# First routing done block by block inside the first attention, and expert rows gathered by token number

**Profile.** One profiled execution on the slowest core, in us unless ns is written; L12 is line 12 of the kernel. 1 busy time (PEld: TensorE's weight loads), 2 busy tenths in 40 slices (PEclk: granted clock), 3 DMA queues, 4 the chain that ended last, 5 costly groups with the idle time before them and its releaser, 6 DMA issues. The chain is left out here.

```text
span 994.1 us, 16366 instructions
## 1 busy us (share of the span) xinstructions
PE 806.0 (81%) x5736; PEld 698.9 (70%) x5736; DVE 591.0 (59%) x1425; ACT 465.4 (47%) x909; POOL 347.2 (35%) x347
## 2 busy tenths in 40 slices
PE   3078888887999799889952699989999833999995
PEld 2046565664637699888951589989989833999995
DVE  5535545532461356455551678788998577777773
ACT  0012444442321567666750255555555323778881
POOL 4536223120173011222243444347374430143333
PEclk8555999997895799999985799999999866999998
DMA  7169566430031699989947000001010106587863
GB/s 239 20 133 144 111 130 132 109 77 1 1 122 48 214 341 335 319 296 323 328 163 170 0 1 1 1 10 36 11 43 10 43 25 213 162 244 236 237 176 38
DMA packets 63041, 130.28 MB, mean 131 GB/s; under 512 B 13652, under 2 KB 49505, under 8 KB 53248
## 3 DMA queue, kind: packets, MB, share of 16 engines
q1 hardware_dynamic: 42480, 107.92, 32.4%
q0 software_dynamic: 20208, 20.21, 12.2%
q10 hardware_dynamic: 288, 1.31, 0.3%
HBM read 105.45 MB, written 25.80 MB: 132 GB/s over the span
## 5 line engine op out<-in xcount | busy, mean ns | idle before, releaser
L155 PE MATMUL PS<-w_high,e_hT_high 128*128 128x256 f32 x376 | 109.2, 290 | 3.7 <-DVE e_hT_low L999 3.7
L155 PE MATMUL PS<-w_low,e_hT_high 128*128 128x256 f32 x376 | 106.6, 284 | 0.0
L155 PE MATMUL PS<-w_high,e_hT_low 128*128 128x256 f32 x376 | 106.5, 283 | 0.0
L2264 POOL DMA_INDIRECT out<-keyval,e_to x24 | 49.8, 2073 | 119.2 <-DVE keyval L2317 105.2
L1764 POOL TENSOR_TENSOR rn<-ss,half_neg 128x16 f32<-128x16 f32 x16 | 46.6, 2916 | 92.5 <-DVE ss L1876 92.5
L155 PEld LDWEIGHTS PS<-w_high,e_hT_high 128*128 128x128 f32 x376 | 72.0, 192 | 4.4 <-issue 3.9
L155 PEld LDWEIGHTS PS<-w_low,e_hT_high 128*128 128x128 f32 x376 | 72.1, 192 | 0.0
L155 PEld LDWEIGHTS PS<-w_high,e_hT_low 128*128 128x128 f32 x376 | 72.1, 192 | 0.0
L985 POOL TENSOR_TENSOR e_seen<-half_neg 128x1 f32 (+1 forms) x23 | 13.9, 605 | 165.0 <-DVE e_y L1029 165.0
L559 PE MATMUL PS<-keys,q_high 128*128 128x308 f32 x128 | 53.4, 466 | 18.2 <-DVE peak L727 14.6
L2274 DVE TENSOR_TENSOR w_low<-w_sb,w_high 128x2048 fp32r<-128x2048 f32 x22 | 50.3, 2289 | 26.2 <-ACT w_high L2222 26.2
(11 more groups left out here) (297 smaller groups left out, 2385.7 us busy)
## 6 DMA issues: line engine op xcount, KB each, us to landing
w_sb<-in_e0w SPq DMA_DIRECT2D x24, 1024.0 KB, 7.2
w_sb<-in_e1w SPq DMA_DIRECT2D x23, 1024.0 KB, 5.6
e_w_other<-in_e0w SPq DMA_DIRECT2D x22, 1024.0 KB, 5.6
stack<-q_dram POOLq DMA_DIRECT2D x48, 128.0 KB, 4.9
slots<-zeros SPq DMA_DIRECT2D x6, 520.0 KB, 6.4
e_rows<-slots SPq DMA_DIRECT2D x12, 260.0 KB, 6.9
e_rows<-slots SPq DMA_DIRECT2D x23, 128.5 KB, 3.0
e_b_sb<-in_e0b SPq DMA_DIRECT2D x23, 128.0 KB, 3.6
```

What stands on the lines that cost most here:

```text
L155: ins = nc.tensor.matmul(out, left(a), right(b), start=first and n == 0, stop=last and n == 2)
L2264: nc.gpsimd.indirect_dma_start(out=k.out, out_offset=bass.IndirectOffsetOnAxis(ap=to[:, i, n:n + 1], axis=0), in_=y[:, i % Y_RING, n, :], ...
```

**Old kernel.**

| | before |
|---|---|
| median of 3 runs | 995.0 us (993.73 to 996.64) |
| profiled execution | 995.94 us, span 994.1 us |
| PE (TensorE matmul) busy | 806.0 us, 81% |
| PEld (weight load) busy | 698.9 us, 70% |
| DVE (VectorE) busy | 591.0 us, 59% |
| ACT (ScalarE) busy | 465.4 us, 47% |
| POOL (GpSimd) busy | 347.2 us, 35% |
| DMA | 130.28 MB, mean 131 GB/s |

**Reference program.**

```
x = x + attn0(layernorm(x), ctx)              # 16 heads of 16, softmax
x = x + experts0(layernorm(x))                # 8 experts of 256-1024-256, gelu, the best one per token
x = x + attn1(layernorm(x), ctx)              # 16 heads of 64; q and k to unit length, no softmax, then an MLP
x = x + experts1(layernorm(x))                # 16 experts (12 MLPs), the best two per token, with a capacity

# experts0: expert_id = argmax(x @ wr + br); y = gelu(x @ w1[e] + b1[e]) @ w2[e] + b2[e]
# attn1 has no softmax, so keys and values fold into one matrix per head ahead of the queries:
#   kv[h] = (k[h] / max(|k[h]|, 1e-12)).T @ v[h] ;  keyval = kv @ wo
```

**Change tried.** The stage `route0_stage` goes. Its projections of keys and values for the second attention move into period -2, its pair products and keyvals into period -1. The keys stay unscaled, and their norms are divided out of the values. The weights wk1, wv1 and wo1 are loaded in the context stage. Routing of block R runs in period R+2 on TensorE's spare bank M, so there is one more period (s = 9). Each expert has a fixed region of 16 blocks of slots; only token numbers are scattered, and the normalised rows are stored in token order. In the experts, a tile's token numbers are loaded and its rows gathered by an indirect DMA; the second bias is added by a matmul with a row of ones instead of a broadcast load.

```diff
 # context_stage, SyncE
                 sp.dma_start(k.wo0[:, :, :], k.ap["wo0"]).then_inc(k.w0_in, 16)
+                for to, name in ((k.wk1, "wk1"), (k.wv1, "wv1"), (k.wo1, "wo1")):
+                    sp.dma_start(to[:, :, :], k.ap[name]).then_inc(k.kv_w_in, 16)
...
 # attention0_stage, SyncE
-                for s in range(-2, BLOCKS0):
+                def store_rows(R):
+                    sp.wait_ge(rows_ready, R + 1)
+                    sp.dma_start(k.rows0[2 * R * P:(2 * R + 2) * P, :].rearrange("(t p) d -> p t d", p=P),
+                                 k.XN[:, 2 * R:2 * R + 2, :]).then_inc(rows_stored, 16)
+
+                for s in range(-2, LAST + 1):
...
+                sp.wait_ge(experts_known, 1)
+                e = expert_of_tile(k, sp, 0)
+                load_w1(k, sp, "e0", e)
+                load_w2(k, sp, "e0", e)
...
 # attention0_stage, GpSimd
+                def root_rows(R):
+                    pool.wait_ge(measured, R + 1)
+                    nc.gpsimd.tensor_tensor(k.rstd[:, 2 * R:2 * R + 2], k.rstd[:, 2 * R:2 * R + 2],
+                                            k.half_neg[:, 0:2], ALU.pow).then_inc(rooted, 1)
+
+                def scatter_rows(R):
+                    pool.wait_ge(slots_ready, R + 1)
...
+                    for t in (2 * R, 2 * R + 1):
+                        to = bass.IndirectOffsetOnAxis(ap=k.slot0[:, t:t + 1], axis=0)
+                        nc.gpsimd.indirect_dma_start(out=k.tokens0, out_offset=to,
+                                                     in_=k.small["token_no"][:, t:t + 1],
+                                                     in_offset=None).then_inc(scattered, 16)
...
 # attention0_stage, TensorE
+                def project1(n, weights, bank, waits, made):
...
+                    for q in range(2):
+                        for c in range(KC):
+                            last = nc.tensor.matmul(k.PS[0:rows, bank + q, :], k.cnT[:, c, b, a:a + rows],
+                                                    weights[:, c, q * 512:(q + 1) * 512],
+                                                    start=c == 0, stop=c == KC - 1)
+                    last.then_inc(made, 1)
...
+                def keyvalue_step(s, u):
+                    if s == -2 and u < 8:
+                        if u == 0:
+                            pe.wait_ge(k.kv_w_in, 16 * 3)
+                        if u % 2 == 0:
+                            project1(u // 2, k.wk1, BANK_S, (keys_kept, keys_squared), keys_made)
+                        else:
+                            project1(u // 2, k.wv1, BANK_O, (values_kept,), values_made)
+                    if s == -1:
+                        if u == 0:
+                            pair_product(0)
+                        for n in range(2 * u, min(2 * u + 2, BATCH * IC)):
+                            if n + 1 < BATCH * IC:
+                                pair_product(n + 1)
+                            keyval_product(n)
+
+                def turn_rows(R):
+                    pe.wait_ge(rows_ready, R + 1)
+                    pe.wait_ge(q_ready, min(BLOCKS0, R + 5))
+                    at_least(pe, slots_ready, R)
...
+                def score_rows(R):
+                    pe.wait_ge(hT_ready, R + 1)
...
+                def rank_rows(R):
+                    pe.wait_ge(chosen, R + 1)
...
+                    route = {4: turn_rows, 6: score_rows, 8: rank_rows}
...
+                        if real(s - 2) and u in route:
+                            route[u](s - 2)
+                        keyvalue_step(s, u)
...
 # attention0_stage, VectorE
+                    route = {0: measure_rows, 2: normalise_rows, 7: choose, 9: find_slots}
...
+                find_tiles()
...
 # experts0_stage, SyncE
+                def load_tokens(n, arrived):
+                    sp.dma_start(token[:, n:n + 1], k.tokens0.rearrange("(i p) a -> i p a", p=P)[
+                        bass.ds(block_of_tile(n), 1), :, :].rearrange("a p d -> p (a d)")).then_inc(arrived, 16)
...
-                    sp.dma_start(rows[:, r, :], k.slots0.rearrange("(i p) d -> i p d", p=P)[
-                        bass.ds(2 * j + r, 1), :, :].rearrange("a p d -> p (a d)")).then_inc(rows_in[r], 16)
...
+                    if n == 1:
+                        for later in range(FIRST_TOKENS, count):
+                            load_tokens(later, tokens_in)
...
 # experts0_stage, TensorE
+                    pe.wait_ge(b2_in[r], 16 * (j + 1))
+                    nc.tensor.matmul(k.PS[:, BANK_Y + r, 0:D], k.small["ones"][0:1, :], b2_sb[:, r, :],
+                                     start=True, stop=False)
...
 # experts0_stage, GpSimd
+                def gather(i):
+                    j, r = i
+                    pool.wait_ge(numbered, after(i))
...
+                    nc.gpsimd.indirect_dma_start(
+                        out=rows[:, r, :], out_offset=None, in_=k.rows0,
+                        in_offset=bass.IndirectOffsetOnAxis(ap=taken[:, r:r + 1], axis=0),
+                        bounds_check=N - 1, oob_is_err=False).then_inc(rows_in[r], 16)
...
 # experts0_stage, VectorE, in tile(i, n)
                     low_h(i, 1)
+                    if n == 0:
+                        dve.wait_ge(tokens_in, 16 * (count - FIRST_TOKENS))
+                    if n is None or n + 2 < count:
+                        number((i[0] + 1, i[1]))
```

More of the change, by code:

```diff
@@ L457, in store_q @@
                     sp.wait_ge(q_ready, B + 1)
-                    for part in range(2):
+                    for part, rows in enumerate((q_high_rows[:, B % 2, :, :], q_low_rows[:, :, :])):
                         sp.dma_start(k.q_dram[B, part, :, :].rearrange("(h p) t -> p h t", p=P),
-                                     q_parts[part][:, B % 2, :, :].bitcast(F32)).then_inc(q_stored[B % 3], 16)
+                                     rows.bitcast(F32)).then_inc(q_stored[B % 3], 16)
                 def store_tops(B):
@@ L629, in project_o @@
                     last.then_inc(o_made, 1)
-                for s in range(-2, BLOCKS0 + 1):
+                def project1(n, weights, bank, waits, made):
+                    b, j = divmod(n, 2)
+                    a, rows = CTX_SPLIT[j]
+                    for sem_kept in waits:
+                        at_least(pe, sem_kept, n)
+                    for q in range(2):
[4 more added lines that the diff above has]
+                    last.then_inc(made, 1)
@@ new lines, in pair_product @@
+                def pair_product(n):
+                    b, i = divmod(n, IC)
+                    pe.wait_ge(keys_kept, 2 * b + 2)
+                    pe.wait_ge(keys_squared, 4)
+                    pe.wait_ge(values_ready, 2 * b + 2)
+                    at_least(pe, pairs_ready, 2 * (n - 1))
+                    for j, (a, rows) in enumerate(CTX_SPLIT):
+                        last = nc.tensor.matmul(k.PS[:, BANK_S + n % 2, 0:P], values1(b)[0:rows, j, i * P:(i + 1) * P],
+                                                keys1(b)[0:rows, j, i * P:(i + 1) * P], start=j == 0, stop=j == 1)
+                    last.then_inc(pairs_made, 1)
@@ new lines, in turn_rows @@
+                def turn_rows(R):
+                    pe.wait_ge(rows_ready, R + 1)
+                    pe.wait_ge(q_ready, min(BLOCKS0, R + 5))
+                    at_least(pe, slots_ready, R)
+                    for i in range(2):
+                        for c in range(KC):
+                            last = nc.tensor.transpose(M[:, c * WB + i * P:c * WB + (i + 1) * P],
+                                                       k.XN[:, 2 * R + i, c * P:(c + 1) * P], k.ident)
+                    last.then_inc(rows_turned, 1)
@@ new lines, in score_rows @@
+                def score_rows(R):
+                    pe.wait_ge(hT_ready, R + 1)
+                    for i in range(2):
+                        for c in range(KC):
+                            last = nc.tensor.matmul(M[:, i * E0:(i + 1) * E0], hT[:, c, i, :],
+                                                    k.small["wr0"][:, c, :], start=c == 0, stop=c == KC - 1)
+                    last.then_inc(rows_scored, 1)
+                def rank_rows(R):
+                    pe.wait_ge(chosen, R + 1)
+                    if R == BLOCKS0 - 1:
+                        nc.tensor.matmul(M[:, COUNTS:COUNTS + E0], k.small["ones"], upto[:, TILES, :],
+                                         start=True, stop=True)
+                    nc.tensor.matmul(M[:, RANKS:RANKS + 2 * E0], k.small["tri"], one_hot[:, 2 * R:2 * R + 2, :],
+                                     start=True, stop=False)
+                    nc.tensor.matmul(M[:, RANKS:RANKS + 2 * E0], k.small["ones"], upto[:, 2 * R:2 * R + 2, :],
+                                     start=False, stop=True).then_inc(ranked, 1)
@@ L709, in _ @@
                             keep_o(2 * (s - 1) + u // 7)
+                        if real(s - 2) and u == 4:
+                            keep_rows(s - 2)
```

(90 more changed lines are left out.)

502 lines of the change are left out of this document (202 added, 300 removed).

**Outcome.** Slower: a run takes 8.6% more time than it did.

The kernel became slower: 1081.66 us median of 4 runs (1072.7 to 1085.1) against 994.49 us of before, a ratio of 1.0859 (95% interval 1.0784 to 1.0933). The profiled execution took 1084.71 us, its span is 1082.9 us.

The account below looks back on a forecast made before the run. It took TensorE, working in order and seldom idle, as the bound. Terms -61 + 26 + 11 - 3 + 17 = -10, plus 7 for number loads, left -3 to -4 against 994.49: 991 us, range 968 to 1014.

Parts of the forecast that it names:

- 21 loads of single numbers: plus 7: In the experts, 21 number loads stand ahead of the third tile's weights and VectorE waits for all: plus 7 us.
- The sentence on the other side: Number loads and VectorE's choosing steps hold TensorE some 25 us above the terms; time near 1012 us; slower given 0.35.
- The pair products should need half on a busy TensorE: plus 11: Sixteen pair products moved into period -1 need half their slow-clock time and partly fill TensorE's waits: plus 11 us.
- 61 us fall away: From the routing stage's begin to the first expert, about 86 us shrink to an estimated 25, so 61 fall away.
- The eight projections: Moved into period -2: 32 us, some 6 back through quicker scores, so the period grows by 26 us.
- The blockwise routing: Periods 0 on: router's turns and scores over eight blocks plus 17, period 0 starting at full clock minus 3; +14 us.
- The bias products: In the experts, the bias row on TensorE and its smaller load were to about cancel.

**Why the prediction was wrong.**

**The main cause is that the gathered rows come too late in every second tile of the first experts.** The forecast counted the gather once, ahead of the first tile, and took the loop of 20 tiles as unchanged. It went from 152.5 to 194.7 us: 26.6 us of waiting for rows, in 12 of 20 tiles, and a granted clock of 0.90 where it had been 1.00. These 42.3 us are the largest part of the 91.8 us by which the span missed the forecast. With the same gathers issued one tile sooner the loop took 149.6 us, with TensorE busy throughout, and the kernel 1014.36 us instead of 1081.66 (some 19 us of that difference lies in the second opening period, which was short in its profile, 28.9 us for 48.1). With the rows loaded as plain blocks ahead of the weights and no gather the loop took 154.1 us and the kernel 1011.19. A version that only filled a pause in the first opening period had the second one as short, 27.6 us, and the gathers of the changed kernel; it took 1064.13 us, with 200.2 us in the loop. Earlier gathers are no quicker: their median is 6.8 us from issue to landing, against 6.0 in the changed kernel. There a gather leaves GpSimd behind the store of an earlier result and, in the tiles that wait, mostly 1.3 us behind 2 MB of weights, with one product of 3.7 us left to cover it. Moving only VectorE's preparation of the row numbers within the turn brought it 0.5 us forward, and the loop took 199.0 us.

The slow landing goes with the weights. The gathers of the loop land 7.2 to 8.2 us after the issue of the weights that they follow, whether they leave 0.8 us behind them (6.4 us from issue to landing) or 2.7 (4.8); the one gather that leaves 8.8 us behind the nearest weights lands in 3.3 us. The first gather of the stage, with no store ahead of it, takes 6.4 us at 0.9 us behind its weights. That is read from the trace; no version was run without the weights. The Trainium skill, "DMA: Bandwidth & Descriptors", Anatomy of one DMA — SWDGE (gpsimd) path, gives about 2.0 us fixed and bytes over 436 GB/s for a DMA from GpSimd, by which the 128 KB of a tile would take some 2.3 us, an estimate. The 3.3 us away from the weights are 1.0 us above it, the medians of 6.0 and 6.8 us beside them far above.

**"21 loads of single numbers: plus 7" had the right mechanism and a third of the size.** SyncE took 22.7 us for them, 1.08 us each, and the third tile's weights stood behind. Besides, VectorE waited for all of them before it set the third tile's row numbers. From the first tile's products to the third's it took 35.4 us where it had taken 14.9, +20.5; with the loads spread over the tiles, 18.6. The sentence on the other side named these loads as a danger, but allowed 25 us in all for them and VectorE's steps, and not the loop; 25 us on top of 991 would also be 1016, and not the 1012 that it gives.

**"The pair products should need half on a busy TensorE: plus 11" held in some executions only.** In the profiled one the second opening period took 48.1 us, +31.1, at a granted clock of 0.50 with TensorE busy for 46.52 us of it. In the profile of another version, with this part unchanged, it took 28.9 us, about the forecast. With a pause of 2.0 us ahead of it filled by the last projection, 27.6 us at 1.00, and the four runs of that version lay within 6.3 us. But the fill is not shown to be what decides it: with the pause left in, the period was short in three of six profiles (28.9 us each) and long in three (47.6 to 48.1). The profile of before had the warning: there the same products ran from 300 to 320 us with TensorE busy for 20.00 of 20.00 us at a clock of 0.50, so being busy had not brought the full clock back:

```profile
300.00:320.00 20.00, 20.00 (x53) 14.57 (x53) 2.60 (x9) 3.46 (x9) 6.01 (x7) 0.50 0.13 46
```

The Trainium skill, "TensorE: Matmul & The Clock Gate", Part 1: The HAM clock gate, says that the clock rises when TensorE is kept busy; these stretches do not agree, as the profile counts busy time.

**"61 us fall away" at the routing's end was 43.0.** The forecast allowed 25 us for one block's chain, the table of tiles and two dependent loads. From the last projection to VectorE's last step it took 18.0 us, and from the stage's end to the first product 12.9. Between them lay 15.65 us, for which the forecast had no term; only the issue of the first weights is to be seen in them. Delaying the first weights until the token numbers were scattered changed that by 1 us only, so the scatter is not the cause; the rest is open.

**What was right.** The eight projections cost +22.4 us in the first opening period (forecast +26). The blockwise routing cost +18.2 us over the other periods, of which 5.4 us is a wait for keys that GpSimd now spreads later (forecast +14). The bias products add 10 us of work to TensorE in the loop, and once the rows are in time the loop is no longer than before's (149.6 us for 152.5).

The stretches sum to 88.8 us, the whole difference of the spans, where the forecast was -3. The work moved into the attention cost 71.7 us (22.4 + 31.1 + 18.2) for the 43.0 gained at the routing's end, so taking the routing apart lost 28.7 us in this execution before the experts began, and would have lost 9.5 with the second opening period at 28.9 us. No version with both the earlier gathers and the spread loads was tried; 1014.36 less 16.8 would be some 998 us, an estimate, and so about the time of before.

**What to carry to other kernels.**

When rows that came as plain blocks are to be gathered, write down for one turn of the loop when the gather is issued, behind what on its own engine and behind which other transfers, and when the rows are wanted; here one tile more of lead was worth 45 us of 195. Count small transfers by their issue, one after the other, on the engine whose later loads matter. Price work that is moved by rows of the same instructions at the clock that they ran at, and do not hope for the other one.

**What the runs showed of the hardware.**

In the loop of the changed kernel a gather of 128 rows of 1 KB, issued 0.8 to 2.7 us behind 2 MB of weights of another queue, landed in 4.8 to 6.5 us, always 7.2 to 8.2 us after the issue of the weights. Issued 8.8 us behind the nearest weights, one landed in 3.3 us.

The same 129 TensorE instructions took 48.1 us at a granted clock of 0.50 in one execution and 28.9 us at 0.94 in one of another version, in which that part of the program was the same. The clock fell in both just after pauses of TensorE; in one it came back within 5 us, in the other it stayed at 0.50 through the 48.1 us, with TensorE busy for 46.52 of them.

A load of 128 single numbers of 4 bytes from a place read out of a table took SyncE 1.08 us each in a row (22.7 us for 21), though each landed in 2.0 us.
